# Attention scores of a 12-phase transformer stack: fp32 matmuls on 32-row units in place of bf16 stacks built by DMA

### What does this kernel compute?

```python
def attention(h, ctx, Wq, Wk, Wv, Wo, bo, scale, mask):      # per batch, 16 heads of 8
    q, k, v = split_heads(h @ Wq), split_heads(ctx @ Wk), split_heads(ctx @ Wv)
    scores = einsum('hid,hjd->hij', q, k) * scale + mask       # masks in self attention of layers 2, 3
    probs = softmax(scores, axis=-1)
    return merge_heads(einsum('hij,hjd->hid', probs, v)) @ Wo + bo

for layer in range(4):
    x = x + attention(layernorm(x), layernorm(x), ...)
    x = x + attention(layernorm(x), context, ...)              # layer 1 normalises the context too
    x = x + feed_forward[layer](layernorm(x))
```

### Which lines change?

The scores are made from plain fp32 values. The 16 heads form four units of four heads; a unit takes 32 partitions (8 features of 4 heads), and q and k are projected straight into this order by four matmuls each. GpSimd makes KH and QH, four copies of k and of q, side by side, each multiplied by a column of zeros and ones that leaves one head's features. One fp32 matmul a unit, 32 rows deep and up to 512 columns wide, then gives the scores of four heads; eight an item replace 32 bf16 ones. All seven DMAs an item fall away. The maxima are split by reading the upper 16 bits of the fp32 values as bf16 (2 VectorE operations for 4), transposed, copied by ScalarE, and added to the turned scores by 16 bf16 matmuls that are 32 rows deep. GpSimd makes VE, RSTD and XN; ScalarE copies V where it has no bias; the residuals and the clearing of PT are gone. The order on every engine is new, the loads of the start are too: one slot of X, the identity, the columns and the first weights come first, the context is turned later, and all weights are issued without waits in between.

```diff
+        QK = sb("QK", [128, RING, 2 * S])
+        QH = sb("QH", [128, RING, 4, S])
+        KH = sb("KH", [128, RING, 4 * S])
...
+        MT = sb("MT", [128, 2, S], BF16)
...
+        def of_unit(packed, u):
+
+            return packed[:, u:D:UNITS]
...
+        def unit(u):
+            return slice(ROWS * u, ROWS * (u + 1))
...
+            def normalise(it):
+                p = it.n % 2
+                wait(pool, *all_to("x_moments", it.n))
+                wait(pool, *all_to("x_normed", it.n - 2))
+                nc.gpsimd.tensor_scalar(VE[:, p:p + 1], MV[:, p, 1:2], EPS, None, ALU.add).then_inc(sem["x_eps"], 1)
+                wait(pool, *all_to("x_eps", it.n))
+                nc.gpsimd.tensor_tensor(RSTD[:, p:p + 1], VE[:, p:p + 1], NHALF[:, 0:1], ALU.pow).then_inc(sem["x_rstd"], 1)
+                wait(pool, *all_to("x_rstd", it.n))
+                wait(pool, *all_to("xT_psum", it.n - 2))
+                nc.gpsimd.tensor_scalar(XN[:, p, :], X[:, it.slot, :], MV[:, p, 0:1], RSTD[:, p:p + 1],
+                                        ALU.subtract, ALU.mult).then_inc(sem["x_normed"], 1)
...
+            def by_heads(it):
+
+                r, k = ring(it), it.keys
+                pool.wait_ge(sem["heads_summed"], 2)
+                wait(pool, *all_to("plain_ready", it.n))
+                wait(pool, *all_to("s_psum", ring_before(it)))
+                nc.gpsimd.tensor_tensor(KH[:, r, 0:4 * k].rearrange("p (i k) -> p i k", i=4),
+                                        QK[:, r, S:S + k].unsqueeze(1).to_broadcast([128, 4, k]),
+                                        HM[:, :].unsqueeze(2).to_broadcast([128, 4, k]), ALU.mult).then_inc(sem["km_ready"], 1)
+                wait(pool, *all_to("st_psum", ring_before(it)))
+                nc.gpsimd.tensor_tensor(QH[:, r, :, :], QK[:, r, 0:S].unsqueeze(1).to_broadcast([128, 4, S]),
+                                        HM[:, :].unsqueeze(2).to_broadcast([128, 4, S]), ALU.mult).then_inc(sem["qm_ready"], 1)
...
+            def split_maxima(it):
...
+                def upper(m):
+                    return NEGM[:, p, :, m, :].bitcast(BF16)[:, :, 1::2]
+
+                wait(dve, *all_to("max_read", it.n))
+                nc.vector.tensor_tensor(NEGM[:, p, :, 1, :], NEGM[:, p, :, 0, :], upper(0), ALU.subtract).then_inc(sem["m_mid"], 1)
+                wait(dve, *all_to("m_mid", it.n))
+                nc.vector.tensor_tensor(NEGM[:, p, :, 2, :], NEGM[:, p, :, 1, :], upper(1), ALU.subtract).then_inc(sem["m_low"], 1)
...
+            def plain(it):
+                r, width = ring(it), S + it.keys
+                wait(act, *all_to("s_psum", ring_before(it)))
+                wait(act, *all_to("st_psum", ring_before(it)))
+                wait(act, *all_to("qm_ready", ring_before(it)))
                 wait(act, *all_to("k_psum", it.n))
+                if it.biased:
+                    act.wait_ge(sem["bq_ready"], 1)
+                    j = COLS[f"bq{it.layer}{it.letter}"][0] - COLS["bq1s"][0]
+                    nc.scalar.activation(QK[:, r, 0:S], A1[:, 0:S], ACT.Identity, bias=BQK[:, j:j + 1])\
+                      .then_inc(sem["plain_ready"], 1)
+                    nc.scalar.activation(QK[:, r, S:width], A1[:, S:width], ACT.Identity, bias=BQK[:, j + 1:j + 2])\
+                      .then_inc(sem["plain_ready"], 1)
                 else:
+                    nc.scalar.activation(QK[:, r, 0:width], A1[:, 0:width], ACT.Copy).then_inc(sem["plain_ready"], 2)
+            def copy_maxima(it):
+                wait(act, *all_to("mT_psum", it.n))
+                wait(act, *all_to("st_psum", it.n - 2))
+                nc.scalar.activation(MT[:, it.n % 2, :], M_BANK[:, 0:S // 2].bitcast(BF16), ACT.Copy).then_inc(sem["mT_ready"], 1)
...
+                if it.att:
+                    for u in range(UNITS):
+                        nc.tensor.matmul(A1[unit(u), 0:S], of_unit(att_w(it, 0), u), XT[:, it.slot, :],
+                                         start=True, stop=True, skip_group_check=True)
+                    for u in range(UNITS):
+                        last = nc.tensor.matmul(A1[unit(u), S:S + it.keys], of_unit(att_w(it, 1), u), source(it),
+                                                start=True, stop=True, skip_group_check=True)
+                    last.then_inc(sem["k_psum"], 1)
...
-                for i in range(4):
-                    h = 4 * i + u
-                    last = nc.tensor.matmul(bank[:, i * it.keys:(i + 1) * it.keys], stack_of(it, h, 0, MAX_AT, S),
-                                            stack_of(it, h, 1, MAX_AT, it.keys), start=not it.masked, stop=True, skip_group_check=True)
-                last.then_inc(sem["s_psum"], 1)
+                nc.tensor.matmul(bank[:, 0:4 * it.keys], QK[unit(u), ring(it), 0:S], KH[unit(u), ring(it), 0:4 * it.keys],
+                                 start=not it.masked, stop=True, skip_group_check=True).then_inc(sem["s_psum"], 1)
...
+                nc.tensor.matmul(bank[0:it.keys, :].rearrange("p (i q) -> p i q", i=4), QK[unit(u), ring(it), S:S + it.keys],
+                                 QH[unit(u), ring(it), :, :], start=not it.masked, stop=False, skip_group_check=True)
+
+            def less_maxima(it, u):
+
+                if u == 0:
+                    wait(pe, *all_to("mT_ready", it.n))
+                bank = T_BANK[u % 2]
                 for i in range(4):
-                    h = 4 * i + u
-                    last = nc.tensor.matmul(bank[0:it.keys, i * S:(i + 1) * S], stack_of(it, h, 1, 128, it.keys),
-                                            stack_of(it, h, 0, 128, S), start=not it.masked, stop=True, skip_group_check=True)
+                    last = nc.tensor.matmul(bank[0:it.keys, i * S:(i + 1) * S], SEL[unit(u), i, 0:it.keys],
+                                            MT[unit(u), it.n % 2, :], start=False, stop=True, skip_group_check=True)
                 last.then_inc(sem["st_psum"], 1)
 
+            def pair(far, turning, first, second):
+
+                if far and far.att:
+                    scores(far, first)
+                    scores(far, first + 1)
+                if turning and turning.att:
+                    turned_scores(turning, second)
+                    turned_scores(turning, second + 1)
+                    less_maxima(turning, second)
+                    less_maxima(turning, second + 1)
...
-                    turned_scores(cur, 0)
-                    turned_scores(cur, 1)
+                    pair(far, cur, 0, 2)
                     finish(old)
-                    if out_later(old):
-                        project_out(old)
                     project_v(prev)
-                    if early(far):
-                        scores(far, 0)
-                    turned_scores(cur, 2)
-                    if early(far):
-                        scores(far, 1)
-                    if nxt and nxt.att:
-                        turn_maxima(nxt)
-                    turned_scores(cur, 3)
-                    if not early(far):
-                        turn_x(new)
                     sums(cur, 0)
                     sums(cur, 1)
-                    if early(far):
-                        turn_x(new)
+                    if nxt_att:
+                        turn_maxima(nxt)
+                    turn_x(new)
                     sums(cur, 2)
                     sums(cur, 3)
+                    pair(far, nxt, 2, 0)
                     project(new)
-                    if early(far):
-                        scores(far, 2)
-                    elif far and far.att:
-                        scores(far, 0)
-                        scores(far, 1)
                     probs_times_v(cur)
-                    if far and far.att:
-                        for u in range(3 if early(far) else 2, 4):
-                            scores(far, u)
-                    if not out_later(cur):
-                        project_out(cur)
+                    project_out(cur)
                     routes(n)
                     continue
-                if kind_is(cur, "geglu"):
-                    start_feed(cur)
-
-                    wait(pe, *all_to("hid_done", n - 1))
-                    fc1(cur, T_BANK[0], F, "gate_psum")
```

More of the change, by code:

```diff
@@ L286, in pt, with ring, ring_before, v_heads @@
             return PT[:, n % 2, 4 * slot:4 * slot + 4, :]
+        def unit(u):
+            return slice(ROWS * u, ROWS * (u + 1))
+        def ring(it):
+            return it.turn % RING
+        def ring_before(it):
+            return ATT_ITEMS[it.turn - RING].n if it.turn >= RING else -1
+        def v_heads(it):
+            return bass.AP(tensor=V32[:, :, :, :].tensor, offset=it.slot * H * 4 * DH,
+                           ap=[[SLOTS * H * 4 * DH, it.keys], [16 * DH, H // 4], [5 * DH, 4], [1, DH]])
+        def v_psum(it):
+            return A0[0:it.keys, D:2 * D].rearrange("p (c r e) -> p c r e", r=4, e=DH)
         block = stack.enter_context(nc.Block())
```

(154 more changed lines are left out.)

478 lines of the change are left out of this document (138 added, 340 removed).

### What did one profiled run look like?

The page is one execution under the profiler, slowest core; times in us unless marked ns, Lnnn a source line. Parts: engine busy times, 40 slices in busy tenths (PEclk is TensorE's granted clock), DMA queues, the critical chain, the costliest instruction groups (busy, mean ns, idle before and its releaser), DMA issues.

```text
span 510.8 us, 13011 instructions; the slowest of 8 cores (494.7 to 510.8 us)
## 1 busy us (share of the span) xinstructions
PE 383.2 (75%) x4828; PEld 309.4 (61%) x4828; DVE 280.7 (55%) x929; ACT 206.2 (40%) x519; POOL 101.2 (20%) x175
## 2 busy tenths in 40 slices
PE   1459776777686878878999999885678548977686
PEld 0337555556574656657998898554556426655566
DVE  6556665654566776774422434764754235666442
ACT  1214343353343453445555566242333403342244
POOL 7321133211211232110000110122311201132110
PEclk9999888899978996899999999998988866997779
DMA  5675664550656332200000220515320353453300
GB/s 143 88 117 106 124 97 99 102 196 15 82 95 53 47 59 40 35 4 2 1 2 5 29 31 13 54 24 45 37 31 2 27 37 34 49 46 39 33 2 21
DMA packets 59060, 26.35 MB, mean 52 GB/s; under 512 B 50215, under 2 KB 56488, under 8 KB 58920
## 3 DMA queue, kind: packets, MB, share of 16 engines
q1 hardware_dynamic: 59000, 25.54, 34.2%
HBM read 10.02 MB, written 0.26 MB: 20 GB/s over the span
## 4 chain that ended last, share of the span: by engine, by line
issue 78%; POOL 16%; PE 2%; DMA 2%; ACT 1%; SPq 0%; POOLq 0%; DVE 0%; ACTq 0%
POOL PARTS L426 5%; POOL RSTD L402 4%; POOL XB L418 4%; POOL PT L421 3%; DMA ROW<-rows 2%; PE OB L1040 1%; PE T L1027 1%; POOL GATE L413 1%; ACT PT L840 0%; PE OB L1007 0%; PE MB L1017 0%; ACT L840 0%; POOLq L417 0%; POOL CRSTD L406 0%; POOLq L147 0%
## 5 line engine op out<-in xcount | busy, mean ns | idle before, releaser
L792 ACT ACTIVATE PT<-T 77x512 f32<-77x512 f32 (+1 forms) x144 | 81.1, 592 | 111.9 <-PE T L986 110.0
L508 DVE TENSOR_REDUCE NEGM<-S 128x4 f32<-128x308 f32 (+1 forms) x144 | 83.0, 595 | 26.9 <-PE S L972 25.6
L972 PE MATMUL S<-QKS 125*128 125x128 bf16 (+1 forms) x576 | 54.3, 232 | 37.4 <-DMA QKS<-PARTS 35.4
L972 PEld LDWEIGHTS S<-QKS 125*128 125x128 bf16 x576 | 40.6, 112 | 54.9 <-DMA QKS<-PARTS 39.4
L402 POOL TENSOR_TENSOR RSTD<-VE,NHALF 128x1 f32<-128x1 f32 x55 | 30.1, 548 | 210.9 <-DVE VE L456 210.9
L986 PE MATMUL T<-QKS 128*128 128x128 bf16 (+1 forms) x576 | 57.6, 236 | 8.7 <-DMA QKS<-MT 5.3
L426 POOL TENSOR_TENSOR PARTS<-QK,PARTS 128x256 bf16<-128x256 f32 x36 | 24.1, 669 | 184.6 <-ACT PARTS L827 184.6
L515 DVE RECIPROCAL REC<-OB 128x128 f32<-128x128 f32 x36 | 34.5, 957 | 40.4 <-PE OB L1007 40.3
L799 ACT ACTIVATE XT<-A,COL 128x128 f32<-128x128 f32 x55 | 25.2, 458 | 74.2 <-PE A L917 74.1
L986 PEld LDWEIGHTS T<-QKS 128*128 128x128 bf16 (+1 forms) x576 | 42.9, 117 | 19.0 <-ACT PT L792 6.4
L917 PE MATMUL A<-TILE,XN 128*128 128x128 f32 x55 | 19.9, 361 | 42.9 <-DVE XN L462 39.8
(11 more groups left out here) (125 smaller groups left out, 550.0 us busy)
## 6 DMA issues: line engine op xcount, KB each, us to landing
QKS<-PARTS SPq DMA_DIRECT2D x216, 64.0 KB
W<-weights SPq DMA_DIRECT2D x14, 512.0 KB, 4.9
ROW<-rows SPq DMA_DIRECT2D x1, 896.0 KB, 8.6
W<-weights SPq DMA_DIRECT2D x3, 256.0 KB, 6.5
QKS<-QKS SPq DMA_DIRECT2D x1, 640.0 KB, 8.2
QKS<-MT SPq DMA_DIRECT2D x36, 12.0 KB
X<-x SPq DMA_DIRECT2D x1, 320.0 KB, 3.6
TILE<-tiles SPq DMA_DIRECT2D x1, 320.0 KB, 4.6
```

Source lines behind the costliest of these rows:

```text
L508: nc.vector.tensor_reduce(NEGM[:, it.n % 2, u:H:4], S_BANK[u % 2][:, 0:4 * it.keys].rearrange("p (h k) -> p h k", h=4), AX.X, ALU.max, neg ...
L792: nc.scalar.activation(PT[0:it.keys, it.n % 2, 4 * u:4 * u + 4, :].rearrange("p h s -> p (h s)"), T_BANK[u % 2][0:it.keys, :], ACT.Exp, sc ...
L972: last = nc.tensor.matmul(bank[:, i * it.keys:(i + 1) * it.keys], stack_of(it, h, 0, MAX_AT, S), stack_of(it, h, 1, MAX_AT, it.keys), star ...
```

### How long did it take before?

| | |
|---|---|
| time, median of 3 runs | 514.29 us (511.57 to 515.36) |
| profiled execution, span of the slowest core (core 2) | 510.8 us |
| TensorE busy (matmul, weight load) | 383.2 us (75%), 309.4 us (61%) |
| VectorE, ScalarE, GpSimd busy | 280.7 us (55%), 206.2 us (40%), 101.2 us (20%) |
| mean granted TensorE clock of core 2 | 0.913 |
| DMA queue 1 | 59000 packets, 25.54 MB, 34.2% of 16 engines |
| DMAs QKS<-PARTS, QKS<-MT | 216 and 36 |

### What happened to the run time?

New time over old: 1.352, so slower.

The changed kernel takes 693.12 us (690.92 to 696.68, 4 runs) against 513.63 us before: 1.352 times as long, 95% interval 1.346 to 1.358.

What follows compares the result with a forecast made beforehand. TensorE was taken as the bound, busy 75% of the span, its gaps ending at the DMA-built stacks and XN. The sum was 514 - 5 (scores) - 35 (stacks) - 20 (XN) - 12 (fill) + 10 (GpSimd) = 452 us, range 420 to 492.

Steps and rivals of the forecast that it cites:

- Four units overlap, so the score work is 2.16 us an item and 0.8 us for the maxima: TensorE's score work: 32-row units overlap in fours, 78 us plus 29 us for maxima, 107 us against 112, about 5 us less.
- The DMA wait goes, 35 us: TensorE's 35.4 us wait for the DMA-built stacks disappears because the change removes the stacks, about 35 us less.
- Half of the wait for XN goes, 20 us: TensorE's 39.8 us wait for XN halves: GpSimd makes XN with two fewer handovers and VectorE has less work; 20 us less.
- 10 us back for GpSimd's products: GpSimd's two 128x512 multiplications an item, 1.1 to 1.3 us each, sometimes hold up scores or XN: 10 us added.
- The fill is 12 us shorter: Kernel start: turned scores, first at 38.5 us before, start earlier without stack DMAs, one slot's X and first weights ahead; 12 us.
- The way to the other side: Score matmuls: 32-row units overlap only in pairs, 4.0 us an item, adding 66 us; slower by over 1% had chance 0.10.

### Why was the prediction wrong?

**The main cause.** The change was forecast at 452 us and took 693 us, 1.352 times the 513.6 us of before. The scores had been turned from 128-row bf16 matmuls into 32-row fp32 ones, which cost little only when four run at once. In masked self attention a 128-row mask matmul stood between every two of them, they ran one by one, and TensorE's clock fell to about half: with the masks issued ahead of the four units, and nothing else changed, the kernel took 567.0 us, so this order cost 126 us, the fall of the clock that came with it included. The second cause was the clock in cross attention. With the masks ahead and the sums and probabilities times V of cross attention on 128 rows in place of 77, the kernel took 533.0 us, 34 us less. With the splitting of the maxima also moved behind X on VectorE, it took 519.7 us, 1.018 times the kernel before (1.001 to 1.034).

**"Four units overlap, so the score work is 2.16 us an item and 0.8 us for the maxima."** The overlap held where nothing stood between the units and the clock was full: four took 1.14 us where 1.08 us had been forecast, and the maxima of a pair 0.33 us, 2.94 us an item at this pace against the 2.96 us forecast. It failed in the 8 masked items. There one unit with its mask took 1.36 us at full clock and 2.57 us at half, eight of them an item, and the masked phases grew from 41.4 to 106.0 us and from 36.0 to 97.5 us. The diff showed a mask call inside each unit; the forecast priced all 36 items as unmasked. The term was too small elsewhere too: with the masks ahead, the sums on 128 rows and the split moved (519.7 us), the unit matmuls still took 107 us where 78 us had been forecast, and the maxima 32.5 us in place of 29 us. Where attention items begin or end, an item has no second one beside it, and its units run in groups of one or two: 28 such groups took 45.6 us, against 61.7 us for 58 groups of four.
**The clock was left out.** Every price was taken from rows near full clock, and the sum put a change of the clock at nothing, without a reason. After the change the clock of the slowest core averaged 0.703, with 0.54 (nearly all of it at the lower of the two levels, 1.2 GHz) in both the masked phase of layer 2 and cross attention of layer 0. Three runs show what lowered it. With the score matmuls on all 128 rows, in unchanged order and number, all cores had 0.98 or more and the kernel took 602.5 us (one run), although no units overlapped; the masked phases took 59.4 and 54.8 us in place of 106.0 and 97.5 us. Of these 89 us about 17 us are the change of mode told above (an estimate from 0.27 us in each of 64 units), the rest is the clock. With the masks ahead and cross attention's sums back on 128 rows its clock in layer 0 rose from 0.54 to 1.00, and the phase fell from 49.5 to 34.6 us. And the kernel before, with these sums on 77 rows and no other part of the change, took 537.3 us, 1.043 times as long, with the clock of that phase at 0.72 in place of 0.90. So the rows that the matmuls drive mattered, not only their time: in the masked phase of layer 2 TensorE was busy 103.3 of 106.0 us and had 0.54. The same page of the Trainium skill, Part 1, ties the gate to how busy the engine has been; in this trace its instructions filled 97% of a stretch with a clock of 0.54, so by the profile's busy time page and trace differ, and the measurement decides.

**"The DMA wait goes, 35 us."** It went: no engine waits for a stack any more. The gain can't be seen in the total, since TensorE's own work grew from 383 to 620 us busy.

**"Half of the wait for XN goes, 20 us."** It did not. TensorE waited 39.8 us for XN before and 30.9 us after, 9 us less; with the masks ahead and full rows in the sums, so near the old pace, it waited 45.6 us. The forecast took fewer handovers for a shorter chain. Yet X itself came late, behind the two small VectorE operations that split the maxima, the first of which took up to 1.02 us in place of 0.17 us when GpSimd made QH beside it. With the split moved behind X the wait was 28.4 us; with XN made by VectorE again, and the split left in place, there was no gain (550.9 us in one run, against 533.0 us). The Trainium skill, "GPSIMD Engine Reference", section "Specifications", says that GpSimd's SBUF interfaces are shared with VectorE and contend with VectorE instructions that have two SBUF inputs; the trace agrees: the subtraction that went from 0.17 to 1.02 us reads two.

**"10 us back for GpSimd's products."** They took 1.04 us each for 512 columns, just under the 1.1 to 1.3 us estimated. The harm that a run shows was the one just told, on VectorE; whether they also held up XN in GpSimd's own order isn't shown.

**"The fill is 12 us shorter."** It was: the first turned scores started at 26.7 us in place of 38.5 us, and the whole first phase ended 8 us earlier.

**The way to the other side** was told as overlap in pairs only, at 518 to 522 us. The mechanism, overlap that fails, was the right one, but it was priced as a uniform property of the units. The units overlapped in fours in the middle of a run of unmasked items, in groups of one or two at its ends, and not at all in the 8 masked items. With 20.6 us for the units and masks of a masked item, as measured at the low clock, in place of 2.16 us, the forecast of 452 us becomes 599 us, still 94 us short of the measured time.

Open stays in part why the mended kernel, at 519.7 us, is 68 us over the 452 us forecast. The score work, 140 us in place of 107 us, is 33 us of it, and the wait for XN, 28.4 us in place of 20 us, another 8 us; the rest isn't taken apart. Masks that need no 128-row matmul weren't tried.

### What carries over to other kernels?

Small-row matmuls are cheap only in company: look at what is issued between them, and put a full-array matmul such as a mask ahead of the group. Before cutting the rows of a matmul, or zero padding, read the granted clock of that stretch; padding to 128 rows paid for itself here, since it kept the clock: 34 us in the new kernel, 23 us in the old one. And on an in-order engine, put nothing that can wait ahead of the operation that the next stage hangs on, least of all a two-input operation beside long GpSimd work.

### What was not expected of the hardware?

- TensorE at 0.54 of its clock while busy for 97% of a stretch (103.28 of 106.00 us), with lone 32-row matmuls; 1.00 in the same phase with the score matmuls on 128 rows, which took 59.4 us.
- A 128-row mask and a unit in turn: 1.36 us with units of 32 rows, 1.09 us with units of 128 rows, both at full clock.
- Sums and probabilities times V on 77 in place of 128 rows: 49.5 against 34.6 us for a cross phase of five items, with the clock at 0.54 and 1.00.
- Reordering masks and units, with the same matmuls, raised the clock of the masked phases from 0.54 and 0.52 to 0.83 and 0.94.
- A VectorE subtraction of 128x16 elements took 0.17 us alone and up to 1.02 us beside a GpSimd product of 128x512 (1.04 us).
